# A post-norm decoder layer on one core: self-attention scores in pairs, the first tile's self-attention on whole f32 operands, and the last tile by halves

## The chip, the cores and the metric

The kernel runs on 1 core of one Trainium2 chip. The metric is the device time of one launch in microseconds. Before the change it is 304.42 us, the median of 3 runs (304.41 to 304.76).

## The reference, cut to what matters

One decoder layer on 16 sequences of 64 tokens, width 256: causal self-attention with 16 heads of 16, then cross attention with 16 query heads of 128 over 4 key/value heads (RMS norm on queries and keys), then a feed-forward layer that takes one of two experts for each token. After each of the three, the residual is added and a layer norm follows.

```python
qkv = einsum('bsd,ed->bse', x, w_qkv) + b_qkv            # 16 heads of 16
scores = einsum('bhqd,bhkd->bhqk', q, k) / sqrt(16) + causal
attn = softmax(scores); out = einsum('bhqk,bhkd->bhqd', attn, v)
x = layernorm(x + out @ w_out.T + b_out)
q = rmsnorm(x @ Wq + bq); k = rmsnorm(ctx @ Wk + bk); v = ctx @ Wv + bv   # heads of 128
x = layernorm(x + softmax(q k / sqrt(128) + mask) v @ Wo)
h0 = gelu(x @ W0a.T + b0a); h1 = relu(x @ W1a.T + b1a)
x = layernorm(x + (h0 @ W0b.T + b0b if expert 0 else h1 @ W1b.T + b1b))
```

## The kernel before, in words

**Tiles and precision.** The 1024 tokens are 4 tiles of 256 (4 sequences each). To keep f32 accuracy, each product is made of three: an operand is split into a high part (rounded by ScalarE) and a low part (what is left, by VectorE or GpSimd), and `product` (line 1235) multiplies high by high, high by low and low by high, as `SPLITS` lists them (line 52). Large operands are split into f32r parts, those of the attention products into f16 parts.

**Self-attention of a tile.** `a_project` (line 1246) makes queries, keys and values of a tile. `a_read` splits them: ScalarE writes the high parts (lines 701 to 723), VectorE the low ones (lines 889 to 911). There are four units to a tile, one for each 32 rows of the head axis (two heads and both halves). For a unit, `a_scores` (line 1283) makes 8 blocks of 128 x 64 from 32-row operands, 3 matmuls each; then come `soft_a` (VectorE, scale and causal mask, line 942), `soft_m` (VectorE, maximum, line 960), `soft_shift` (GpSimd, line 1147), `soft_exp` (ScalarE, line 755), `turn` (TensorE transposes, line 1307), `turn_read` (high on ScalarE, line 762, low on VectorE, line 986), `a_values` (line 1310, 4 blocks of 66 columns, 3 matmuls each; one more column of ones gives the sum) and `o_read` (VectorE). After four units `o_turn`, `a_split`, `a_out` and the first layer norm follow, whose result is transposed (`norm_turn`, line 1350) for the cross attention's queries, `x_query`.

**Cross attention and feed-forward.** 16 units (4 for each tile) of `x_query`, `x_squares`, `x_scores`, softmax, `x_values` and `x_out`; then `f_up` and `f_down` for each tile and expert, `norm` for the last layer norm (statistics on VectorE, power on GpSimd, scaling on ScalarE at line 822), and a store.

**Order.** Each engine has its own queue and runs it in order. `PLAN` (line 112) holds for each engine a list of steps with the times a planner gave them; `engine_order` (line 239) sorts by these times, and only the order counts. `LOADS` (line 64) does the same for the 25 staged transfers: when SP issues it, when ScalarE makes the high part, which engine makes the low part, and when. SP issues all transfers in one queue. From the seventh item on, an item is staged in one of two slots, and its transfer waits until the item two places before it has been split (line 638). TensorE's results go round through 7 PSUM banks (`bank_of`, line 468); a job waits until the engine that last reads the bank's job before has freed it (`wait_bank`, line 477).

**The start.** SP sends `xT`, then `qk` (queries' and keys' weights, 512 KB in one transfer, line 646), then `columns` and small bias rows, then `v`, `ctx` and so on. TensorE's first products need both high parts, the next ones the low part of `qk`, which GpSimd makes.

**The end.** The last job on TensorE is `f_down` of tile 3, expert 1 (24 matmuls); then VectorE adds it to the residual (line 1103), makes the statistics, GpSimd takes the power, ScalarE scales both halves (line 822), and one transfer stores 256 tokens.

```python
                    for b in range(4):
                        for i in range(2):
                            tok = slice(i * T + b * S, i * T + (b + 1) * S)
                            at = 4 * i + b
                            done = product(bank_of(job)[:, at * S:(at + 1) * S],
                                           lambda l, _: a_q[rows32, l, 4 * i + b, :],
                                           lambda l, _: a_k[rows32, l, tok], 1, True)
```

Of the kernel before, what the change touches and what calls it, by code (L numbers as in the profile page):

```python
# [29 lines left out]
D = 256  # L30
NB, S = 16, 64
TOK = NB * S
T = 256
# [20 lines left out]
HIDDEN = -1.0e30  # L54

# [9 lines left out]
    (("x", 0), 0.300, 3.343, "dve", 4.031),  # L65
    (("qk", 0), 0.780, 5.622, "pool", 6.757),
    (("v", 0), 4.140, 7.183, "pool", 10.095),
    (("ctx", 0), 4.620, 8.323, "dve", 11.007),
    (("wk", 0), 6.540, 11.029, "dve", 12.120),
    (("wv", 0), 7.020, 16.904, "pool", 18.039),  # L70
    (("aout", 0), 15.180, 20.789, "pool", 24.808),
    (("ctx", 1), 20.448, 24.817, "dve", 26.837),
    (("x", 1), 25.883, 29.379, "pool", 30.943),
    (("xo", 0), 27.552, 33.060, "dve", 34.151),
    (("xq", 0), 32.018, 36.200, "pool", 38.234),
    (("xq", 1), 35.400, 40.327, "pool", 41.462),
    (("x", 2), 40.643, 45.080, "dve", 45.769),
    (("xo", 1), 43.871, 48.054, "dve", 49.207),
    (("x", 3), 46.484, 51.813, "pool", 53.965),
    (("xq", 2), 50.456, 54.638, "pool", 55.773),  # L80
    (("ctx", 2), 55.040, 58.966, "dve", 60.205),
    (("xo", 2), 58.183, 64.657, "pool", 65.792),
    (("xq", 3), 60.920, 66.320, "dve", 68.038),
    (("xo", 3), 68.201, 72.473, "dve", 106.274),
    (("ctx", 3), 69.287, 153.891, "dve", 154.654),
    (("down", 0), 107.523, 160.050, "dve", 176.406),
    (("down", 1), 155.369, 161.998, "pool", 163.243),
    (("up", 0), 177.655, 190.856, "pool", 191.991),
    (("up", 1), 178.135, 191.805, "dve", 198.279),
# [10 lines left out]
DOWNS = [(t, e) for t in TILES for e in range(2)]  # L100

# [6 lines left out]
NORMED = ((0, 0), (0, 1), (0, 2), (1, 0), (0, 3), (1, 1), (1, 2), (1, 3), (2, 0), (2, 1), (2, 2), (2, 3))  # L108
# [5 lines left out]
        ("a_project", TILES, (6.734, 34.511, 58.841, 95.323)),  # L114
        ("a_scores", A_UNITS, (17.170, 18.084, 20.414, 25.072, 40.678, 43.008, 45.641, 49.008, 67.315, 70.353,
            77.148, 78.062, 110.985, 115.554, 120.327, 122.476)),
        ("turn", SOFT, (22.744, 26.568, 31.019, 31.931, 48.552, 50.938, 53.042, 54.729, 72.986, 78.976, 80.792,
            89.895, 90.351, 94.867, 106.752, 116.468, 125.109, 128.513, 128.969, 137.705, 141.108, 145.219,
            148.558, 159.856, 171.097, 183.590, 191.060, 210.832, 224.407, 230.056, 237.641, 244.822)),
        ("a_values", A_UNITS, (26.214, 30.406, 33.803, 34.157, 52.688, 54.224, 58.133, 58.487, 76.389, 89.541,  # L120
            94.159, 94.513, 137.351, 141.564, 144.865, 148.204)),
        ("o_turn", TILES, (39.177, 63.912, 119.871, 153.196)),
        ("a_out", TILES, (43.922, 71.267, 123.390, 158.137)),
        ("k_project", CHUNKS, (15.754, 18.998, 27.574, 41.592, 68.937, 104.475, 171.553, 177.607)),
        ("v_project", CHUNKS, (21.328, 23.200, 28.990, 32.387, 133.910, 145.675, 187.823, 189.239)),
# [102 lines left out]
            264.334, 269.772, 270.975, 272.081, 275.660, 277.597)),  # L228
        ("gate", TILES, (167.241, 223.593, 241.618, 259.781)),
        ("route", TILES, (194.336, 243.664, 254.311, 265.538)),  # L230
        ("gate_diff", ONCE, (165.588,)),
    ),
    "sp": (
        ("store", TILES, (266.073, 268.995, 280.932, 287.361)),
# [1289 lines left out]
```

## Time and profile before

| | |
|---|---|
| time, median of 3 runs | 304.42 us |
| time of the profiled execution | 302.34 us |
| its span | 300.4 us |
| mean granted TensorE clock | 0.98 |
| TensorE busy | 271.2 us, 90%, 3072 matmuls |
| TensorE weight loads busy | 251.7 us, 84% |
| VectorE busy | 230.8 us, 77% |
| ScalarE busy | 216.0 us, 72% |
| GpSimd busy | 217.9 us, 73% |

The span runs from the first to the last record; the profiled execution's own time is 1.9 us longer, for what lies around the span. All times in rows are from the start of the span. The kernel has a filling stage of some 60 us, in which weights come in and the engines wait for each other, a long stretch in which TensorE hardly rests, and a tail of some 7 us after its last matmul.

### The profile page before, as it was taken

How to read it: one execution, taken by the hardware profiler on the slowest of the kernel's cores; microseconds unless marked ns; L12 is line 12 of the kernel's file. 1: busy time of each engine (PE TensorE's matmuls, PEld its weight loads, DVE VectorE, ACT ScalarE, POOL GpSimd, SP SyncE). 2: the span in 40 equal slices, each digit the busy share in tenths (PEclk: the TensorE clock that was granted, in tenths of full speed). 3: DMA queues.
4: the chain of work that ended last, by engine and by line, in shares of the span. 5: the costliest groups of instructions: out<-in, count | busy, mean ns of one | idle time of the engine just before them, and what ended most of it. 6: DMA issues, size and time to landing. Idle time of an engine off the chain costs nothing.

```text
span 300.4 us, 8160 instructions
## 1 busy us (share of the span) xinstructions
PE 271.2 (90%) x3072; PEld 251.7 (84%) x3072; DVE 230.8 (77%) x481; ACT 216.0 (72%) x479; POOL 217.9 (73%) x231
## 2 busy tenths in 40 slices
PE   1978986899989999999999999999989999997990
PEld 1856875798979999989989989889979889997990
DVE  2577989679998998898989677685597767675652
ACT  4648786889989795849888769988848774445431
POOL 4376478846999767689879999979759996148241
PEclk9999999599999999999999999999999999999996
DMA  6932423342200002000022004000000000001102
GB/s 189 295 82 61 144 96 105 97 140 59 61 4 2 0 2 72 2 1 3 2 65 79 1 2 143 1 2 0 2 2 0 4 2 0 2 0 37 35 1 71
DMA packets 13038, 14.04 MB, mean 47 GB/s; under 512 B 2372, under 2 KB 10440, under 8 KB 13000
## 3 DMA queue, kind: packets, MB, share of 16 engines
q1 hardware_dynamic: 13000, 13.53, 15.2%
q8 instruction: 24, 0.39, 0.6%
q14 instruction: 14, 0.11, 0.1%
HBM read 12.47 MB, written 1.05 MB: 45 GB/s over the span
## 4 chain that ended last, share of the span: by engine, by line
PE 43%; POOL 14%; DVE 12%; issue 12%; ACT 11%; SPq 6%; DMA 1%; ACTq 0%; POOLq 0%; DVEq 0%
PE bank L1240 23%; PE bank_out L1448 8%; PE bank L1307 3%; PE bank L1432 3%; DVE queries L1046 2%; POOL sq_lo L1199 2%; PE bank L1265 2%; POOL scores L1142 2%; POOL q_rms L1206 2%; ACT queries L794 2%; POOL scores L1152 1%; PE bank L1323 1%; SPq L642 1%; POOL scores L1147 1%; PE bank L1356 1%
## 5 line engine op out<-in xcount | busy, mean ns | idle before, releaser
L1240 PE MATMUL bank<-acts,w_xq 128*128 128x256 f32 x384 | 50.0, 287 | 0.5 <-issue 0.5
L1448 PE MATMUL bank_out<-w_xo,attn 128*128 128x256 f32 x384 | 48.7, 282 | 0.9 <-issue 0.5
L1240 PEld LDWEIGHTS bank<-acts,w_xq 128*128 128x128 f32 x384 | 47.2, 192 | 1.4 <-issue 1.4
L1448 PEld LDWEIGHTS bank_out<-w_xo,attn 128*128 128x128 f32 x384 | 46.0, 188 | 1.3 <-issue 1.3
L1199 POOL TENSOR_TENSOR sq_lo<-sq,sq_hi 128x512 f16<-128x512 f32 x32 | 37.2, 1170 | 8.5 <-ACT sq_hi L804 8.0
L1147 POOL TENSOR_TENSOR scores<-scores,peak 128x512 f32<-128x512 f32 x32 | 33.9, 1058 | 9.8 <-DVE peak L960 9.7
L794 ACT ACTIVATE queries<-bank,cols 128x256 f16<-128x256 f32 x64 | 30.8, 481 | 2.7 <-PE bank L1240 1.8
L796 ACT ACTIVATE sq<-bank,cols 128x256 f32<-128x256 f32 x64 | 31.2, 487 | 0.0
L1046 DVE SCALAR_TENSOR_TENSOR queries<-bank,cols,queries 128x256 f16<-128x256 f32 x64 | 27.5, 475 | 4.1 <-ACT sq L796 3.8
L755 ACT ACTIVATE scores<-scores 128x512 f32<-128x512 f32 x32 | 20.0, 635 | 11.8 <-POOL scores L1147 11.7
L1206 POOL TENSOR_TENSOR q_rms<-q_ms,minus_half 128x8 f32<-128x8 f32 x16 | 26.4, 1650 | 2.7 <-DVE q_ms L1056 2.6
L1240 PE MATMUL bank<-w_a,parts 128*128 128x256 f32 x192 | 25.4, 284 | 3.2 <-issue 1.9
L762 ACT ACTIVATE probsT<-bank 128x512 f16<-128x512 f32 x32 | 19.1, 599 | 12.4 <-PE bank L1307 11.2
L1240 PEld LDWEIGHTS bank<-w_a,parts 128*128 128x128 f32 x192 | 23.9, 190 | 3.9 <-issue 3.9
L814 ACT ACTIVATE attn<-bank,value_bias 128x512 fp32r<-128x512 f32 x32 | 20.5, 681 | 7.6 <-PE bank L1432 7.5
L1240 PE MATMUL bank<-w_kv,parts 128*128 128x512 f32 x96 | 25.4, 403 | 0.3 <-DVE parts L886 0.3
L986 DVE TENSOR_TENSOR probsT<-bank,probsT 128x512 f16<-128x512 f32 x32 | 21.5, 680 | 5.0 <-ACT probsT L762 4.8
L1240 PE MATMUL bank<-acts,w_kv 128*128 128x256 f32 x192 | 25.3, 285 | 0.0
L1307 PE MATMUL bank<-ident,scores 128*128 128x128 f32 x128 | 21.1, 293 | 4.2 <-ACT scores L755 3.2
L1064 DVE SCALAR_TENSOR_TENSOR attn<-bank,value_bias,attn 128x512 fp32r<-128x512 f32 x32 | 22.5, 738 | 3.0 <-ACT attn L814 3.0
L1240 PEld LDWEIGHTS bank<-acts,w_kv 128*128 128x128 f32 x192 | 23.7, 191 | 0.6 <-issue 0.6
L960 DVE TENSOR_REDUCE peak<-scores 128x8 f32<-128x512 f32 x32 | 21.6, 676 | 3.2 <-POOL scores L1142 1.6
(132 smaller groups left out, 655.4 us busy)
## 6 DMA issues: line engine op xcount, KB each, us to landing
stage<-in_Wo SPq DMA_DIRECT2D x4, 512.0 KB, 3.8
stage<-in_Wq SPq DMA_DIRECT2D x4, 512.0 KB, 3.9
resid<-in_x SPq DMA_DIRECT2D x4, 256.0 KB, 4.5
stage<-in_WdownT SPq DMA_DIRECT2D x2, 512.0 KB, 3.7
stage<-in_WupT SPq DMA_DIRECT2D x2, 512.0 KB, 4.1
out<-resid SPq DMA_DIRECT2D x4, 256.0 KB, 2.1
stage<-in_ctxT SPq DMA_DIRECT2D x3, 256.0 KB, 3.8
stage<-in_xT SPq DMA_DIRECT2D x3, 256.0 KB, 3.0
```

Of the source, the lines that this page charges most:

```text
L794: act.activation(query_slots(queries[:, u % PAIR, 0, pair * 512:(pair + 1) * 512], e), head, ACT.Identity, bias=bias).then_inc(s_q_hi, 1)
L796: act.activation(query_slots(sq[:, pair, :], e), head, ACT.Square, bias=bias)\
L960: dve.tensor_reduce(peak[:, :], blocks(scores_of(k)), AX.X, ALU.max)\
L986: dve.tensor_tensor(pairs_of(k)[:, 1, :], bank_of(job_of("turn", k))[:, :], pairs_of(k)[:, 0, :], ALU.subtract).then_inc(freed["dve"], 1)
L1046: done = dve.scalar_tensor_tensor(at[1], blocks(bank_of(job)[:, e * T:(e + 1) * T]), cols[:, C_BQ + GH * g + h:C_BQ + GH * g + h + 1], at[ ...
L1064: dve.scalar_tensor_tensor(side_of(1, parity), blocks(bank_of(job_of("x_values", u, parity))[:, :]), value_bias[:, g:g + 1], side_of(0, pa ...
L1147: pool.tensor_tensor(at, at, each_block(peak[:, :]), ALU.subtract).then_inc(s_shifted, 1)
L1199: pool.tensor_tensor(sq_lo[:, pair, :], sq[:, pair, :], sq_hi[:, pair, :], ALU.subtract)\
L1206: pool.tensor_tensor(q_rms[:, k % DEEP, :], q_ms[:, :], minus_half[:, :], ALU.pow)\
L1240: done = pe.matmul(out_ap, still(a, c), moving(b, c), start=start and c == 0 and i == 0, stop=c == chunks - 1 and i == len(SPLITS) - 1)
L1307: done = pe.transpose(bank_of(job)[:, at], scores_of(k)[:, at], ident[:, :])
L1448: done = pe.matmul(out_bank[:, j * D:(j + 1) * D], attn_x[:, a, j, h, :], w_xo_v[:, g, b, h, :], start=g == j == h == i == 0, stop=g == XK ...
```

## The change

**Scores in pairs.** `a_scores` now handles two units (2k, 2k+1) at once, in two banks. It waits for both banks first, then the matmuls of the two units alternate: they use different 32-row groups. The same 48 matmuls are issued. `f16` splits stay, but for tile 0.

**Whole operands in tile 0** (`WHOLE = (0,)`). Queries, keys, values and transposed probabilities are kept as plain f32, and each product is one matmul of f32 by f32 instead of three of f16. ScalarE writes the queries and values, VectorE the keys; the low parts (lines 893, 902, 910 and 986 of before) fall away. `v_whole` lies in the room of `queries`, so the first cross attention unit's `q_parts` waits for `a_values` of unit 3, and GpSimd clears it ahead of its two other memsets.

**First weights in two pieces.** SP sends the queries' half of `qk` and the keys' half as two transfers, one more than before ahead of everything else; ScalarE makes the high parts in two pieces of 512 elements for each partition instead of one of 1024. The low part stays one instruction on GpSimd, and waits for both.

**Last tile by halves.** `f_down` of tile 3, expert 1 becomes two jobs `f_last` of 12 matmuls, one for each 128 tokens. For each, VectorE adds, makes the statistics and, after GpSimd's two small instructions, scales too (`last_end`); ScalarE and the bias instruction fall out of this tail. Each half has a transfer of its own.

**A new order** for all engines. Beside the above, near the start: on ScalarE the high part of `aout` comes behind the first `soft_exp` and `turn_read`; on TensorE `k_project` 3 comes before the scores of tile 1; the low part of `xq` 1 moves from GpSimd to VectorE, that of `x` 2 from VectorE to GpSimd; VectorE's `rows` comes behind `constants`.

The diff, cut to its core (the tables of times are cut to a few lines of each that show the moves):

```diff
+WHOLE = (0,)
@@ LOADS: SP issue, ScalarE high part, engine and time of the low part
-    (("qk", 0), 0.780, 5.622, "pool", 6.757),
-    (("v", 0), 4.140, 7.183, "pool", 10.095),
+    (("qk", 0), 0.780, 4.483, "pool", 6.343),
+    (("v", 0), 4.620, 7.663, "pool", 8.697),
...
-    (("aout", 0), 15.180, 20.789, "pool", 24.808),
+    (("aout", 0), 15.660, 24.432, "pool", 25.152),
...
-    (("xq", 1), 35.400, 40.327, "pool", 41.462),
-    (("x", 2), 40.643, 45.080, "dve", 45.769),
+    (("x", 2), 37.001, 42.122, "pool", 43.230),
+    (("xq", 1), 40.835, 45.018, "dve", 47.649),
@@ PLAN
-        ("a_scores", A_UNITS, (17.170, 18.084, 20.414, 25.072, 40.678, 43.008, 45.641, 49.008, 67.315, 70.353,
-            77.148, 78.062, 110.985, 115.554, 120.327, 122.476)),
+        ("a_scores", A_PAIRS, (16.887, 18.701, 42.044, 45.548, 70.793, 80.931, 114.470, 124.092)),
...
@@ SP
+                    elif ITEMS[i][0] == "qk":
+                        sp.dma_start(item_stage(i)[:, :, 0:D], item_source(i)[:, :, 0:D]).then_inc(s_q_staged, 16)
+                        sp.dma_start(item_stage(i)[:, :, D:2 * D], item_source(i)[:, :, D:2 * D])\
+                            .then_inc(s_staged[slot_of(i)[0]], 16)
...
+                elif name == "store_last":
+                    sp.wait_ge(s_last_normed, k + 1)
+                    sp.dma_start(out[(NC - 2 + k) * 128:(NC - 1 + k) * 128, :], resid[:, NC - 2 + k, :])\
+                        .then_inc(s_stored, 16)
@@ ScalarE, a_read of a whole tile
+                        for e in range(2):
+                            done = act.activation(a_q_whole[:, :, e * S:(e + 1) * S], blocks(bank_of(job)[:, :]),
+                                                  ACT.Copy, scale=cols[:, C_HEAD + e:C_HEAD + e + 1])
...
+                        for x in range(2):
+                            done = act.activation(v_half(v_whole, x), bank[half[x]], ACT.Copy)
@@ ScalarE, q_parts
+                    elif pair == 0:
+                        wait_filled(act, job_of("a_values", 4 * max(WHOLE) + 3))
@@ VectorE
+                elif name == "a_read" and k in WHOLE:
...
+                        done = dve.tensor_scalar(a_k_whole[:, part], bank_of(job + 1)[:, part], a_k_bias[:, c:c + 1],
+                                                 None, ALU.add)
...
+                elif name == "f_last":
...
+                    dve.scalar_tensor_tensor(resid[:, c, :], bank_of(job)[:, 0:D], routed[:, NT - 1, k, 1:2],
+                                             resid[:, c, :], ALU.mult, ALU.add).then_inc(freed["dve"], 1)
+                    wait_read(dve, job)
+                    dve.bn_stats(last_stats[:, k, :], resid[:, c, :]).then_inc(s_last_stats, 1)
+                    dve.wait_ge(s_last_stats, k + 1)
+                    dve.bn_aggr(last_moments[:, k, :], last_stats[:, k, :]).then_inc(s_last_moments, 1)
+                elif name == "last_end":
...
+                    dve.tensor_scalar(resid[:, c, :], resid[:, c, :], last_moments[:, k, 0:1], last_rstd[:, k:k + 1],
+                                      ALU.subtract, ALU.mult).then_inc(s_last_normed, 1)
@@ GpSimd
+            pool.memset(v_whole, 0.0).then_inc(s_whole_zero, 1)
...
+                elif name == "last_norm":
+                    pool.wait_ge(s_last_moments, k + 1)
+                    pool.tensor_scalar(last_var[:, k:k + 1], last_moments[:, k, 1:2], LN_EPS, None, ALU.add)\
...
+                    pool.tensor_tensor(last_rstd[:, k:k + 1], last_var[:, k:k + 1], minus_half[:, 0:1], ALU.pow)\
@@ TensorE, a_scores
-                            done = product(bank_of(job)[:, at * S:(at + 1) * S],
-                                           lambda l, _: a_q[rows32, l, 4 * i + b, :],
-                                           lambda l, _: a_k[rows32, l, tok], 1, True)
-                    done.then_inc(filled, 1)
+                            for unit in range(2 if k // 2 in WHOLE else 0):
+                                r = 2 * (k % 2) + unit
+                                done = pe.matmul(bank_of(job_of(name, k, unit))[:, at * S:(at + 1) * S],
+                                                 a_q_whole[32 * r:32 * r + 32, at, :],
+                                                 a_k_whole[32 * r:32 * r + 32, tok], start=True, stop=True)
...
+                            for n, (low_q, low_k) in enumerate(() if k // 2 in WHOLE else SPLITS):
+                                for unit in range(2):
+                                    r = 2 * (k % 2) + unit
+                                    done = pe.matmul(bank_of(job_of(name, k, unit))[:, at * S:(at + 1) * S],
+                                                     a_q[32 * r:32 * r + 32, low_q, at, :],
+                                                     a_k[32 * r:32 * r + 32, low_k, tok], start=n == 0, stop=n == 2)
@@ TensorE, a_values
+                            if whole(k):
+                                done = pe.matmul(bank_of(job)[:, pair * VW:(pair + 1) * VW],
+                                                 whole_pairs(k)[:, pair * 128:(pair + 1) * 128],
+                                                 v_whole[:, j, 4 * i + r, :], start=True, stop=True)
@@ TensorE, f_last
+                    product(bank_of(job)[:, 0:D], lambda l, c: hid_parts(NT - 1, 1)[:, l, c, k * 128:(k + 1) * 128],
+                            lambda l, c: w_down[:, 1, l, c, :], FC, True).then_inc(filled, 1)
```

## Rows read from the trace of the kernel before

**Rows 1.** Windows: stretch, length, busy us (instructions) PE, PEld, DVE, ACT, POOL, granted clock, DMA.

```profile
21.00:42.00 21.00, 17.19 (x167) 14.63 (x166) 16.70 (x34) 16.98 (x42) 13.90 (x14) 1.00 0.34 103
42.00:59.00 17.00, 12.91 (x165) 11.23 (x165) 14.70 (x27) 12.50 (x27) 13.16 (x14) 0.81 0.32 94
59.00:160.00 101.00, 99.33 (x1310) 93.56 (x1309) 91.18 (x199) 83.70 (x187) 79.01 (x75) 1.00 0.12 33
160.00:293.00 133.00, 127.72 (x1308) 120.35 (x1306) 94.99 (x192) 90.97 (x202) 99.75 (x115) 1.00 0.06 17
```

**Rows 2.** Windows: the half-clock stretch. Columns as in rows 1.

```profile
53.00:59.20 6.20, 5.33 (x41) 4.80 (x42) 4.01 (x7) 5.16 (x10) 4.71 (x7) 0.50 0.30 87
```

**Rows 3.** Timeline, first tile: start, us, engine, line, operation [idle before, releaser].

```profile
6.28 2.42 POOL L1117 TENSOR_TENSOR w_a<-values,w_a 128x1024 fp32r<-128x1024 f32 x1 [3.67 <-ACT w_a L699]
...
8.75 2.93 PE L1265 MATMUL bank<-acts,w_a 128*128 128x256 f32 x12 [0.36 <-POOL w_a L1117]
...
10.89 1.06 ACT L699 ACTIVATE w_kv<-stage 128x1024 fp32r<-128x1024 f32 x1 [2.71 <-DMA stage<-in_Wk]
...
13.74 1.55 PE L1240 MATMUL bank<-w_kv,parts 128*128 128x512 f32 x6
```

**Rows 4.** Timeline, 20 to 28 us: the wait for the output weights, and the next context.

```profile
20.66 0.42 SPq L646 DMA_DIRECT2D stage<-in_ctxT  x1
...
22.00 0.63 ACT L699 ACTIVATE w_a<-stage 128x512 fp32r<-128x512 f32 x1 [2.56 <-DMA stage<-in_woutT]
...
22.54 0.61 ACT L755 ACTIVATE scores<-scores 128x512 f32<-128x512 f32 x1
...
25.37 0.63 ACT L699 ACTIVATE parts<-stage 128x512 fp32r<-128x512 f32 x1 [0.87 <-PE bank L1240]
...
27.21 0.68 DVE L886 TENSOR_TENSOR parts<-stage,parts 128x512 fp32r<-128x512 f32 x1
...
27.94 3.04 PE L1240 MATMUL bank<-w_kv,parts 128*128 128x512 f32 x12 [0.29 <-DVE parts L886]
```

**Rows 5.** Groups of instructions by line and form, the whole span, VectorE.

```profile
L986 DVE TENSOR_TENSOR probsT<-bank,probsT 128x512 f16<-128x512 f32 x32 | 21.5, 680 | 5.0 <-ACT probsT L762 4.8
...
L893 DVE SCALAR_TENSOR_TENSOR a_q<-bank,cols,a_q 128x512 f16<-128x512 f32 x8 | 5.6, 746 | 1.3 <-ACT a_q L709 1.1
```

**Rows 6.** Chain of waits, pieces: start, us, what: four f32 transposes of 128 columns.

```profile
32.16 0.44 PE bank L1375 x4
```

**Rows 7.** Timeline, TensorE: the transposes that let the first x_query start.

```profile
54.99 1.12 PE L1356 MATMUL bank<-ident,resid 128*128 128x128 f32 x4 [0.71 <-ACT resid L822]
```

**Rows 8.** Timeline, TensorE: one unit of self scores and what is next.

```profile
71.71 0.87 PE L1240 MATMUL bank<-a_k,a_q 32*128 32x64 f16 x24
72.51 0.87 PE L1240 MATMUL bank<-keys,queries 128*128 128x64 f16 x24
```

**Rows 9.** Chain of waits, pieces: twelve matmuls of x_values, alternating between two row halves.

```profile
104.84 0.76 PE bank L1432 x12
```

**Rows 10.** Windows, line 1432 alone: 20 ns at the start of an x_values.

```profile
86.12:86.14 0.02, 0.02 (x2) 1.00 0.00 0
```

**Rows 11.** Timeline, TensorE: first of 16 one-column matmuls, and what comes behind them.

```profile
90.29 0.17 PE L1401 MATMUL bank<-onebf,sq_hi 128*128 128x1 bf16 x1
...
90.70 1.54 PE L1448 MATMUL bank_out<-w_xo,attn 128*128 128x256 f32 x11
```

**Rows 12.** Timeline, the tail.

```profile
293.10 0.87 DVE L1103 SCALAR_TENSOR_TENSOR resid<-bank,routed,resid 128x256 f32<-128x256 f32 x2 [2.00 <-PE bank L1240]
294.01 0.75 DVE L1025 BATCH_NORM_STATS2 stats<-resid 128x6 f32<-128x256 f32 x2
294.80 0.25 DVE L1030 BATCH_NORM_AGGREGATE moments<-stats 128x2 f32<-128x6 f32 x2
...
295.45 0.71 POOL L1164 TENSOR_TENSOR ln_rstd<-ln_var,minus_half 128x2 f32<-128x2 f32 x1
...
296.80 1.09 ACT L822 ACTIVATE resid<-resid,ln_bias,ln_rstd 128x256 f32<-128x256 f32 x2 [4.56 <-POOL ln_bias L1168]
```

More of the change, by code:

```diff
@@ L90 @@
+    (("xo", 3), 71.515, 78.154, "dve", 109.728),
+    (("ctx", 3), 73.791, 148.909, "dve", 149.586),
+    (("down", 0), 110.988, 161.112, "dve", 177.394),
+    (("down", 1), 151.403, 162.569, "pool", 163.719),
+    (("up", 0), 178.655, 191.464, "pool", 192.614),
+    (("up", 1), 179.135, 192.921, "dve", 194.877),
 )
@@ new lines @@
+        ("a_values", A_UNITS, (25.135, 31.693, 34.521, 35.069, 53.730, 56.214, 61.465, 61.819, 80.172, 93.896,
+            97.594, 98.352, 141.614, 141.968, 146.514, 149.412)),
+        ("o_turn", TILES, (40.208, 67.450, 119.070, 154.344)),
+        ("a_out", TILES, (43.857, 73.764, 125.407, 159.226)),
+        ("k_project", CHUNKS, (15.495, 20.515, 27.451, 40.652, 71.664, 109.027, 172.445, 175.111)),
+        ("v_project", CHUNKS, (21.907, 23.743, 29.092, 33.129, 136.435, 147.312, 188.476, 189.868)),
@@ L271, with jobs_of @@
     "x_query": ("dve",) * 2, "x_squares": ("dve",), "x_scores": ("dve",), "x_values": ("dve",) * 2,
-    "f_up": ("act",), "f_down": ("dve",),
+    "f_up": ("act",), "f_down": ("dve",), "f_last": ("dve",),
 }
+def jobs_of(name, k):
+    if name == "a_project" and k in WHOLE:
+        return "act", "dve", "act"
+    if name == "turn" and k < NA and k // 4 in WHOLE:
+        return ("act",)
+    return STAGE_JOBS.get(name, ())
 READS = {"a_read": "a_project", "turn_read": "turn", "k_turn_read": "k_turn", "k_read": "k_project",
@@ L594, in v_half, with whole, split_no, splits_before @@
             return tile[half[x], :, :, x * HW:x * HW + 2 * SD]
+        def whole(k):
+            return k < NA and k // 4 in WHOLE
+        def split_no(k):
+            return sum(not whole(u) for u in SOFT[:PLACE[k] + 1])
+        def splits_before(t):
+            return sum(u not in WHOLE for u in range(t))
+        def whole_pairs(k):
+            return probsT[:, PLACE[k] % PAIR, :, :].rearrange("p l n -> p (l n)").bitcast(f32)
         def pairs_of(k):
@@ L859, in _ @@
             dve.memset(onebf[:, :], 1.0).then_inc(s_made, 1)
+            dve.wait_ge(s_whole_zero, 1)
+            for x in range(2):
+                done = dve.memset(v_whole[half[x], :, :, x * HW + 2 * SD], 1.0)
+            done.then_inc(s_whole_ones, 1)
             dve.wait_ge(s_v_ones, 1)
@@ L982, in _ @@
                     done.then_inc(freed["dve"], 1)
-                elif name == "turn_read":
-                    dve.wait_ge(s_pt_hi, PLACE[k] + 1)
+                elif name == "turn_read" and not whole(k):
+                    dve.wait_ge(s_pt_hi, split_no(k))
                     dve.tensor_tensor(pairs_of(k)[:, 1, :], bank_of(job_of("turn", k))[:, :],
@@ L1477, in _ @@
                     done.then_inc(filled, 1)
+                elif name == "f_last":
+                    job = job_of(name, k)
+                    wait_item(pe, "down", 1)
+                    pe.wait_ge(s_hid, max(UPS.index((NT - 1, 1, f)) for f in range(2)) + 1)
+                    wait_bank(pe, job)
+                    product(bank_of(job)[:, 0:D], lambda l, c: hid_parts(NT - 1, 1)[:, l, c, k * 128:(k + 1) * 128],
+                            lambda l, c: w_down[:, 1, l, c, :], FC, True).then_inc(filled, 1)
 def kernel(x, ctx_2048, mask_1xSxS2_ff0, L0_attn_w_qkv, L0_attn_b_qkv, L0_attn_w_out, L0_attn_b_out,
```

359 lines of the change are left out of this document (207 added, 152 removed).

## The prediction

> **What bounds the kernel now.** I read the windows first, then the timeline where the windows show idle time, then the chain for prices. From 59 to 160 us TensorE is busy 99.3 of 101 us, and from 160 to 293 us 127.7 of 133 [rows 1]: there its own work sets the pace, and a microsecond taken off it is nearly one off the end. VectorE is close behind in the first of the two, 91.2 of 101. Before 59 us it is otherwise: TensorE rests 3.8 us between 21 and 42 and 4.1 us between 42 and 59 [rows 1], and behind its pauses it runs at 1.2 GHz from 53 to 59.2 (granted clock 0.50) [rows 2]. There chains through all engines decide. Behind the last matmul, at 293.1, comes a pure chain of small steps [rows 12].
>
> **First weights in two pieces.** GpSimd starts the low part at 6.28, right behind ScalarE's copy of 1024 elements, and TensorE's second products start when it is done, at 8.75 [rows 3]. A copy of 1024 takes 1.06 [rows 3], of 512 0.63 [rows 4]. The keys' half lands no earlier than the whole did (copy from about 5.2), so its copy ends at 5.8 instead of 6.2, and GpSimd and TensorE move up by 0.4. But SP issues one transfer more (0.42 [rows 4]) ahead of all others, and ScalarE's copy of `Wk` at 10.89 did wait for its transfer [rows 3]: it moves down by 0.4, its low part with it, to about 13.6, and `k_project` 0, which started at 13.74 [rows 3], finds TensorE free at 13.3 and waits to 13.6. Left: 0.1 us. The first products, over a microsecond earlier, gain nothing beyond it, since the second wait for GpSimd. GpSimd's added memset is hidden in the 3.67 us it idled before 6.28 [rows 3]; were that gone it would cost at most some 2.4 us, which is what GpSimd took for as many elements of a subtraction [rows 3].
>
> **The first tile.** ScalarE's first `soft_exp` ran at 22.54 because the copy of `aout` stood ahead of it and waited 2.56 us for its transfers [rows 4]. In the new order it stands behind, so exp and turn of unit 0 can come some 3 us earlier. What is late next is `ctx` 1: its transfer leaves at 20.66 behind the eight of `aout` and was there by 24.5, since the copy at 25.37 waited its last 0.87 us for TensorE [rows 4]. Now it is there at about 24.9; copy 0.63 to 25.6; exp 1, queued behind it, 0.61 to 26.2; turn 1 0.44 [rows 6] to 26.7, while VectorE makes the low part; then `k_project` 2. It started at 27.94 [rows 4]: 1.2 us gained.
>
> VectorE loses the low parts: two of queries at 0.75 and four of probabilities at 0.68 [rows 5], 4.2 us, beside those of keys (replaced by a plain add) and values. It was busy 16.7 of 21 us between 21 and 42 [rows 1]. That shortens tile 0's chains, but not tile 1's: there `a_read` is as before, and the low part of `xq` 1 now comes to VectorE ahead of the first layer norm, whose transposes, at 54.99 behind ScalarE's scaling [rows 7], open the way to `x_query`. So I take 0.8 of the 1.2 us as what is left at 59. Its ends: 0.4 lost (SP's later transfers and the moved low part), and 3.5 gained (1.2, and up to half of the 5.3 us busy at half clock [rows 2], 2.7, less rounding, if TensorE rests less there). The new wait of the first `q_parts` for `a_values` 3 costs nothing: tile 0's values precede even its first layer norm, and `x_query` comes behind that norm [rows 7].
>
> **The price of a whole f32 product** is in no row. Tile 0 had 3 x 48 matmuls at 0.80/24 = 0.033 us [rows 8], 4.8 us. Lower bound: an f32 matmul costs what an f16 one does, 48 x 0.033 = 1.6. The nearest row is an f32 transpose, 0.44/4 = 0.11 us [rows 6]: 5.3 us. Upper bound: four part-products at that price, 0.44 us: 21.1 us. I take 0.11, the same kind of operand: 0.5 us more on TensorE, hidden in the 3.8 us it rests there. The f32 transpose, 128 columns in 0.11 us, runs at half the pace of one column each cycle. The Trainium skill (FP8 and Floating Point Precision, TensorE Precision Notes) says that true FP32 takes four passes through the array; no product in this trace shows it, and on 64 columns at 2.4 GHz that would be an estimated 0.107 us without its loads, which leaves the sum as it is.
>
> **Scores in pairs.** One unit holds TensorE 0.80 us (71.71 to 72.51) [rows 8]; two cost 1.60. `x_values` alternates between two row halves as the new scores do between two row groups: its matmuls start two within 20 ns [rows 10], and 12 matmuls of 256 columns take 0.76 us [rows 9], where one after another they would need 12 x 0.107 = 1.28. So a pair of units costs between 0.80 (full overlap) and 1.60 (none). I take 0.85, near the row of the same mechanism: 0.75 saved for each pair. Four of the eight pairs lie behind 59 us (tiles 2 and 3): 3.0 us. The other four lie where chains decide: nothing. Of the 3.0 I take 2.0, as VectorE, 90% busy there, keeps its work, and a pair needs two banks at once, both held until both `soft_a` are done. What is queued behind that wait is all of TensorE's further work.
>
> **The tail.** Before, from 293.10: two adds 0.87, statistics 0.75 and 0.25, GpSimd's sum, power 0.71 and bias, scaling 1.09, done at 297.89 [rows 12]. After: the first half is out of the way 1.5 us earlier; the second takes one add 0.44, statistics 0.38 and 0.13, variance 0.23 (the row's gap from 295.05 to 295.45), power 0.55 to 0.71, no bias (the gap of 0.64 from 296.16 to 296.80 is gone), one scaling on VectorE 0.3 to 0.55 (half of 1.09 at most), and some 0.35 in gaps: 2.4 to 2.8 instead of 4.79. I take 2.3 gained (2.0 to 2.4). The transfer behind it stays, 2.5 us to the end of the span.
>
> **Sum:** 0.8 + 2.0 + 2.3 = 5.1 us. The profiled execution, 302.34 (span 300.4, 1.9 around it), would become 297.2. It was 2.1 under the median of the runs, 304.42; I let that stand, and predict 304.4 - 5.1 = 299.3.
>
> **The rivals.**
> A, the forecast, 0.46: 299.3, by its own terms 298 to 301.
> B, the pair does not overlap, 0.13. For it: small matmuls have a floor of their own. Sixteen one-column matmuls took 90.29 to 90.70, 0.41 us [rows 11], 0.026 each, little less than the 0.033 of 64 columns. If each matmul kept it, a pair would cost 48 x 0.026 = 1.25 and save 0.35, four of them 1.4, two thirds of it 0.9: 300.4. The Trainium skill (TensorE: Matmul & The Clock Gate, "Wait — 56ns, not 53.3ns?") states such a floor, about 25 ns from start to start however small N is; by it the change gains little here. Against it: two starts within 20 ns [rows 10].
> C, the start gains its upper end, 3.5 instead of 0.8: TensorE's pauses at 42 to 53 close and the half clock goes; pairs give their 3.0. 295.6, 0.15. For it, VectorE's 4.2 us; against it, the pairs take work from TensorE just there, and so lengthen its pauses.
> D, the middle gives it back: the whole order is new, and pairs wait for two banks. Start and pairs net to nothing, only the tail stays: 302.1; with a further 2 us of new waits 304.1. 0.18, a quarter of it within 0.2% of before.
> E, the other side, 0.08: whole products are dear. Place: scores and values of tile 0, 15 to 36 us. At 0.44 each they need 21.1 instead of 4.8 us, 16.3 more, less 3.8 us of rest there: 12.5 lost against 5.1 gained, 311.8. It decides from 48p - 4.8 = 3.8 + 5.1 on, that is p = 0.285 us. Against it: the transpose's 0.11 [rows 6].
>
> That the change does not do what it says is in B for the pairs; for the tail I see no way.
>
> **Range and chances.** 0.2% (0.6 us) is about what a measurement of this kernel can tell from no change. Faster: A, B, C and three quarters of D, 0.87; within 0.2%: 0.05; slower: E, 0.08 (rounded, D's edge among it). The range leaves out E, half of C's lower side and D's worst: 296.0 to 302.8.
>
> **What would show it.** Right: a window at a pair of tile 2 with 48 matmuls in about 0.85 us; 16 whole products in 1.8 us or less; exp 0 before 20 us; `k_project` 2 near 26.7; the first `x_query` near 58; last matmul at 290.3, 2.5 us from there to the end of the last scaling. Wrong: pairs at 1.25 us or more (B); TensorE's rest before 59 halved (C) or grown past 8 us, or idle of over 10 us between 59 and the last matmul (D, 7 now); whole products over 0.28 us (E).

## The result and the profile after

The changed kernel takes 291.35 us, the median of 4 runs (289.93 to 292.33), against 304.42 (300.88 to 304.76, 4 runs) of the kernel before: a ratio of 0.959, interval 0.951 to 0.967. In a later comparison on one chip, which the ledger below goes by, it was 291.42 (291.10 to 291.87, 6 runs) against 302.91 (301.81 to 305.31, 11 runs), ratio 0.962 (0.959 to 0.965): 11.5 us. The ratios leave out executions in a slower state of the chip, which the medians take in: one of 12 in the run e4 below, three of 12 in e14. The prediction had 299.3, and 296.0 as its lower end. The direction was right, the size was not: the kernel came out 4.65 us under the range.

| | before | after |
|---|---|---|
| profiled execution, its span | 302.34, 300.4 us | 292.33, 290.4 us |
| TensorE busy, matmuls | 271.2 us, 3072 | 270.0 us, 3024 |
| VectorE busy | 230.8 us | 227.6 us |
| first `x_query` starts | 58.89 us | 59.40 us |
| from there to the end of the last matmul | 234.17 us | 226.15 us |
| from the end of the last matmul to the end of the span | 7.4 us | 4.8 us |

The windows of the changed kernel (columns as in rows 1), the first four against [rows 1]:

```profile
21.00:42.00 21.00, 20.08 (x130) 17.41 (x129) 14.95 (x31) 15.25 (x40) 13.24 (x13) 0.95 0.30 92
42.00:59.00 17.00, 12.41 (x169) 9.81 (x168) 15.56 (x29) 12.69 (x28) 13.06 (x15) 0.75 0.36 109
59.00:160.00 101.00, 98.85 (x1332) 93.04 (x1332) 92.50 (x205) 85.79 (x194) 82.67 (x80) 0.99 0.14 39
160.00:285.55 125.55, 124.43 (x1290) 118.58 (x1284) 93.75 (x188) 88.26 (x197) 97.04 (x112) 1.00 0.05 14
59.40:285.55 226.15, 222.88 (x2616) 211.22 (x2614) 185.86 (x391) 173.65 (x390) 179.67 (x190) 1.00 0.09 25
```

And of the kernel before, the stretch that answers to the fifth:

```profile
58.89:293.06 234.17, 227.23 (x2616) 214.02 (x2614) 186.25 (x390) 174.67 (x389) 178.87 (x189) 1.00 0.08 24
```

Both last rows hold the same number of matmuls, 2616. The changed kernel's stretch is 8.0 us shorter: TensorE's rests fell from 6.9 to 3.3 us, its busy time by 4.4. (The ends of matmuls are modelled in the profile, so the sum is firmer than its split into rest and busy time.) The start gave nothing (the first `x_query` is half a microsecond later in this profile), the tail gave its part. Between 160 us and the last matmul TensorE now rests 1.1 us, where it rested 5.3. The largest two of those rests in the kernel before (timeline, TensorE):

```profile
219.46 0.71 PE L1240 MATMUL bank<-w_a,parts 128*128 128x256 f32 x4 [1.30 <-DVE parts L1078]
```

```profile
269.13 4.56 PE L1240 MATMUL bank<-acts,w_kv 128*128 128x256 f32 x36
...
275.56 1.67 PE L1240 MATMUL bank<-w_a,parts 128*128 128x256 f32 x12 [1.87 <-issue]
```

For the second the profile names no releaser. It ends 0.1 us behind VectorE's low part of the hidden values, which itself had waited for GpSimd, where they stood behind three steps of a layer norm (271.61 to 273.75):

```profile
274.36 1.09 DVE L1078 TENSOR_TENSOR parts<-k_raw,parts 128x512 fp32r<-128x512 f32 x1 [2.11 <-POOL parts L1223]
```

Self scores, those of tile 0 on whole f32 operands and a later pair on f16, two of tile 0's units of values, and TensorE's granted clock (timeline, then windows, changed kernel):

```profile
15.86 3.40 PE L1426 MATMUL bank<-a_k,a_q 32*128 32x64 f32 x64
19.19 4.61 PE L1367 MATMUL bank<-w_kv,parts 128*128 128x512 f32 x12
23.64 0.60 PE L1449 MATMUL bank<-ident,scores 128*128 128x128 f32 x4
...
28.05 3.30 PE L1367 MATMUL bank<-w_kv,parts 128*128 128x512 f32 x12 [0.43 <-DVE k_raw L1016]
...
35.34 1.90 PE L1465 MATMUL bank<-queries,probsT 128*128 128x66 f32 x16
37.04 1.68 PE L1395 MATMUL bank<-acts,w_a 128*128 128x256 f32 x12
...
72.41 0.87 PE L1434 MATMUL bank<-a_k,a_q 32*128 32x64 f16 x48
73.21 1.66 PE L1367 MATMUL bank<-w_kv,parts 128*128 128x512 f32 x6
```

```profile
9.00:20.00 11.00, 11.00 (x103) 10.27 (x104) 7.00 (x11) 5.64 (x14) 3.99 (x3) 1.00 0.75 231
20.00:23.00 3.00, 3.00 (x8) 2.30 (x7) 1.28 (x2) 0.63 (x1) 2.75 (x5) 0.50 0.40 115
50.70:60.90 10.20, 7.91 (x51) 6.60 (x52) 8.93 (x20) 7.09 (x13) 8.62 (x10) 0.50 0.32 96
```

A pair holds TensorE 0.80 us (72.41 to 73.21), as long as one unit did [rows 8]. Tile 0's 32 products of scores hold it 3.33 us (15.86 to 19.19), 0.104 each; each is shown as two matmuls. A product of values, on all 128 rows and 66 columns, takes twice that: 8 in 1.70 us (35.34 to 37.04), 0.21 each.

The end (timeline, changed kernel), against [rows 12]:

```profile
285.59 0.48 DVE L1211 SCALAR_TENSOR_TENSOR resid<-bank,routed,resid 128x256 f32<-128x256 f32 x1 [0.27 <-PE bank L1367]
...
286.57 0.18 DVE L1216 BATCH_NORM_AGGREGATE last_moments<-last_stats 128x2 f32<-128x6 f32 x1
...
286.85 0.28 POOL L1293 TENSOR_SCALAR last_var<-last_moments 128x1 f32<-128x1 f32 x1 [0.55 <-DVE last_moments L1216]
...
287.21 0.57 POOL L1296 TENSOR_TENSOR last_rstd<-last_var,minus_half 128x1 f32<-128x1 f32 x1
...
287.81 0.41 DVE L1221 TENSOR_SCALAR resid<-resid,last_moments,last_rstd 128x256 f32<-128x256 f32 x1 [0.76 <-POOL last_rstd L1296]
```

From the last matmul (285.55) to the end of the last scaling: 2.67 us, before 4.83 (293.06 to 297.89). From there to the end of the span: 2.15 us, before 2.55, so the store of half as many tokens is 0.4 us shorter too.

### The profile page after: what moved, and what is told of

It is laid out like the page before. It is cut to its first block, busy times and chain, and to the rows that moved or that the text cites. A ratio compares the mean times of both kernels' runs of the same rounds, so it can differ in the third digit from the quotient of the medians.

```text
span 290.4 us, 8052 instructions
## 1 busy us (share of the span) xinstructions
PE 270.0 (93%) x3024; PEld 251.8 (87%) x3024; DVE 227.6 (78%) x477; ACT 212.6 (73%) x476; POOL 217.9 (75%) x232
## 4 chain that ended last, share of the span: by engine, by line
PE 77%; POOL 9%; ACT 6%; issue 3%; DVE 2%; DMA 1%; SPq 0%; POOLq 0%; ACTq 0%; DVEq 0%
PE bank L1367 40%; PE bank_out L1594 15%; PE bank L1449 5%; PE bank L1578 4%; PE bank L1395 3%; POOL sq_lo L1326 2%; PE bank L1502 1%; DMA values<-in_wqkvT 1%; PE bank L1465 1%; POOL q_rms L1333 1%; PE bank L1426 1%; PE bank L1469 1%; POOL scores L1266 1%; PE bank L1547 1%; PE bank L1521 1%
## 5 line engine op out<-in xcount | busy, mean ns | idle before, releaser
L1326 POOL TENSOR_TENSOR sq_lo<-sq,sq_hi 128x512 f16<-128x512 f32 x32 | 37.8, 1188 | 8.2 <-ACT sq_hi L883 8.2
L1143 DVE SCALAR_TENSOR_TENSOR queries<-bank,cols,queries 128x256 f16<-128x256 f32 x64 | 27.3, 473 | 3.6 <-ACT sq L875 3.3
L1333 POOL TENSOR_TENSOR q_rms<-q_ms,minus_half 128x8 f32<-128x8 f32 x16 | 27.7, 1733 | 2.1 <-DVE q_ms L1153 2.1
L1367 PE MATMUL bank<-w_kv,parts 128*128 128x512 f32 x96 | 27.2, 425 | 0.5 <-DVE k_raw L1016 0.4
L1367 PEld LDWEIGHTS bank<-w_a,parts 128*128 128x128 f32 x192 | 23.9, 191 | 0.2 <-issue 0.2
L1367 PEld LDWEIGHTS bank<-w_kv,parts 128*128 128x128 f32 x96 | 18.1, 200 | 5.1 <-issue 1.5
L1395 PE MATMUL bank<-acts,w_a 128*128 128x256 f32 x96 | 15.9, 322 | 6.8 <-ACT w_a L753 5.8
```

Of the source, the lines that this page charges most:

```text
L1143: done = dve.scalar_tensor_tensor(at[1], blocks(bank_of(job)[:, e * T:(e + 1) * T]), cols[:, C_BQ + GH * g + h:C_BQ + GH * g + h + 1], at[ ...
L1326: pool.tensor_tensor(sq_lo[:, pair, :], sq[:, pair, :], sq_hi[:, pair, :], ALU.subtract)\
L1333: pool.tensor_tensor(q_rms[:, k % DEEP, :], q_ms[:, :], minus_half[:, :], ALU.pow)\
L1367: done = pe.matmul(out_ap, still(a, c), moving(b, c), start=start and c == 0 and i == 0, stop=c == chunks - 1 and i == len(SPLITS) - 1)
L1395: done = pe.matmul(to, w_qkv[:, int(step == 1), q, col:col + 128], acts[:, int(step == 2), q, tile], start=step == c == q == 0, stop=which ...
```

## The experiments

Where a gain in microseconds is named, it is against the kernel before of the same call.

**The code against the order.** The change edits the code and, with it, the written order of every engine. Two kernels have one without the other.

```diff
# e3_order_only: the kernel before
-PLAN, LOADS (its own)
+PLAN, LOADS (of the changed kernel; a pair becomes two adjacent units, f_last an f_down)
```

> The kernel before with nothing but the new order of all engines (two units of scores one behind the other, three f16 matmuls for each product in every tile, one transfer for the first weights, the old tail). Theory 1 (the order closes the rests behind 59 us): rests near 3 us, about 3.5 us faster than before: 300.5 to 301. Theory 2 (the order is neutral): within 1 us of before, 304.

294.47 us against 302.46, ratio 0.974 (0.970 to 0.978): 8.0 us from the order alone, in which the two low parts that change their engine are counted.

```diff
# e4_old_order: the changed kernel
-PLAN, LOADS (its own)
+PLAN, LOADS (of the kernel before, its steps mapped to pairs and halves)
```

> The changed kernel's code (pairs, whole tile 0, first weights in two pieces, last tile by halves) in the order of before, each pair at the place of its first unit. Theory 1: pairs and tail gain 3.2 + 2.2, the rests behind 59 us stay near 7 us: 304.4 - 5.4 = 299. Theory 2 (the pairs close the rests): 295. My forecast of before, which took the order as neutral, says the same as theory 1.

304.05 us, ratio 1.004 (1.001 to 1.007): all the code's edits together gain nothing in the old order, each pair standing where its first unit stood. The row of its windows, then the timeline at the first pair of tile 3, VectorE's step that it waits for, and windows around it:

```profile
59.09:295.71 236.62, 225.70 (x2616) 212.10 (x2614) 187.69 (x393) 174.34 (x389) 178.82 (x190) 0.99 0.08 24
```

```profile
123.73 0.60 PE L1480 MATMUL bank<-ident,heads_out 128*128 128x128 f32 x4
126.31 0.87 PE L1434 MATMUL bank<-a_k,a_q 32*128 32x64 f16 x48 [1.98 <-DVE scores L1039]
```

```profile
125.48 0.68 DVE L1039 SCALAR_TENSOR_TENSOR scores<-bank,causal_sb 128x512 f32<-128x512 f32 x1
```

```profile
124.00:127.00 3.00, 1.02 (x51) 0.82 (x49) 2.57 (x6) 2.46 (x12) 1.04 (x1) 1.00 0.00 0
127.00:133.00 6.00, 6.00 (x68) 5.27 (x60) 4.43 (x9) 3.24 (x6) 3.57 (x4) 0.72 0.01 3
```

The pair waits 1.98 us for a bank that VectorE's scale and mask of an earlier unit (125.48 to 126.16) still reads; a step behind another pair waits 0.87 for the same line. TensorE rests 10.9 us behind the first `x_query`, 4 more than before. Behind the rest of 1.98 us its granted clock falls, to 0.72 in the mean of 127 to 133 us: 1.7 us lost there. So the stretch from the first `x_query` on is 236.62 us, 2.4 longer than before, in spite of the pairs, and the 2.5 us that the tail gives up to the end of the span go into it. The Trainium skill (TensorEngine Tiling (Array Packing), Gotcha 1: PSUM Pressure) says that "Row tiling increases PSUM pressure"; by that rule this wait was to be looked for, and this row shows one of 1.98 us. The second unit of a pair also stands earlier here than in the old order (with its first), so e4 tells of this way of putting pairs into that order, and not of every way.

**Where the order's gain lies.** The kernel before's code, with one order up to a step on every engine and the other behind it: cut at the first `x_query` (about 58 us), at the eleventh (about 160), and at about 259.

```diff
# e8_old_start, e9_new_start, e12_old_to_160, e13_new_to_160, e14_old_to_260
-ORDER = {engine: engine_order(engine) for engine in PLAN}
+ORDER = {engine: first(engine) up to the cut + then(engine) without what has been} 
```

> The kernel before, in its old order up to the first x_query and in the new order from there. By the two traces (234.2 us from the first x_query to the end of the last matmul in the old order, 227.1 in the new; the first x_query at 58.9 and 57.7), theory 1 puts nearly all of the order's 8 us behind the first x_query: about 7 faster than before. Rival (the rests behind come from how the start leaves the engines): 1 to 3 faster.

294.86 us against 302.37, ratio 0.971 (0.967 to 0.975): 7.5 us.

> The reverse: the kernel before in the new order up to the first x_query and in the old order from there. Theory 1: about 1 us faster than before. Rival (the new start closes the later rests): 5 to 7 faster.

303.25 us, ratio 0.999 (0.995 to 1.003). The 7.5 us lie behind the first `x_query`, and the windows from there to the last matmul, of e8 and e9, say the same, 226.9 against 233.9 us:

```profile
58.07:285.01 226.94, 224.49 (x2617) 212.98 (x2614) 185.18 (x388) 173.77 (x390) 179.68 (x189) 1.00 0.08 25
57.02:290.97 233.95, 226.95 (x2617) 213.73 (x2615) 185.68 (x388) 175.32 (x390) 179.33 (x189) 1.00 0.08 24
```

The start's new order does nothing measurable by the times, though in the profiles the first `x_query` comes at 57.0 to 57.7 us in the kernel before's code with the new start (e3, e9, e13) and at 58.1 to 58.9 with the old one. The profiled execution of e9 was one of its fastest (300.87 us, mean granted clock 0.984); eight of the twelve had a mean clock of 0.967 or 0.968 and took 303.05 to 304.69. Why the clock is lower in those no run shows.

> The kernel before with its own order up to the eleventh x_query (about 160 us) and the new order behind it. All of the new order's 7.5 us lies behind the first x_query. Theory (the gain is TensorE's rests, of which 5.3 of 6.9 us lay behind 160 us in the profile of before): most of the gain stays, 4 to 5.5 us, so about 297.5 to 298.5, ratio about 0.984, and the rests at 218 and 274 us are gone. Rival (the gain lies where the pairs and the early cross-attention are ordered anew, between 59 and 160 us): 301 or more, ratio 0.995 or above.

298.81 us against 302.91, ratio 0.987 (0.983 to 0.991): 4.1 us.

> The reverse of the run that kept the old order to 160 us: the kernel before with the new order up to the eleventh x_query and its own order behind it. Theory (the new order's gain is a sum of rests closed at many places, and the stretches add up): the new order whole gave 7.5 to 8 us and its part behind 160 us 4.1, so this gives 3.4 to 4 us, about 299 against a kernel before of 302.7, ratio about 0.988. Rival (a stretch pays only together with the one behind it, since work moved ahead is met by rests later): less than 1.5 us, ratio 0.995 or above.

299.42 us against 302.19, ratio 0.992 (0.989 to 0.995): 2.8 us. The two parts make 6.9 of 7.5 to 8.0, so they nearly add up. The windows of e3, e12 and e13, from the first `x_query` to the last matmul:

```profile
57.67:284.78 227.11, 224.66 (x2616) 213.15 (x2614) 185.02 (x388) 173.59 (x390) 179.57 (x189) 1.00 0.09 25
```

```profile
58.41:288.05 229.64, 226.17 (x2616) 213.97 (x2614) 186.33 (x390) 174.00 (x389) 179.90 (x189) 1.00 0.08 25
```

```profile
57.44:289.27 231.83, 225.89 (x2616) 213.63 (x2614) 184.73 (x388) 174.18 (x390) 178.43 (x189) 1.00 0.08 24
```

Rests are 6.9 us in the kernel before, 2.5 in e3, 3.5 in e12 and 5.9 in e13; e13 keeps the old rests of 1.30 and 1.86 us, shifted by some 4 us. The busy time falls too, by 2.6 us in e3, with the same matmuls: 0.7 of it is in self scores, whose units now stand side by side, 0.5 in transposes of probabilities, the rest scattered.

> The kernel before with its own order up to about 259 us of the trace and the new order behind it, where nothing on TensorE but the place of three feed-forward and norm steps changes. Theory (TensorE's rest of 1.87 us at 273.69 waits for ScalarE's late copy of a hidden part, and the new order closes it): that rest is gone and the kernel is 1.5 to 2 us faster, about 300.9, ratio 0.994. Rival (a closed rest is met by another one further on): within 0.5 us of the kernel before.

303.16 us against 302.19, ratio 1.003 (1.000 to 1.006): my theory fell. Where the kernel before rests, this one does not:

```profile
270.10 4.48 PE L1415 MATMUL bank<-acts,w_kv 128*128 128x256 f32 x36
274.42 0.60 PE L1531 MATMUL bank<-ident,resid 128*128 128x128 f32 x4
274.78 3.12 PE L1415 MATMUL bank<-w_a,parts 128*128 128x256 f32 x24
```

but some 12 us ahead of the place of the old rest (261.1 us, where that began at 273.7) one has opened that waits for a bank which a late residual add reads:

```profile
262.91 0.83 PE L1415 MATMUL bank<-acts,w_kv 128*128 128x256 f32 x5 [1.80 <-DVE resid L1278]
```

1.80 for 1.87. A rest closed at one place came back at another; e12, whose new order begins 100 us earlier, keeps neither.

**Pairs and whole products.**

```diff
# e5_serial_split: the six f16 pairs; e1_serial: all eight
-for block: for unit in range(2): product     # the two units alternate
+for unit in range(2): for block: product     # one unit after the other, the first handed on when it is done
```

> The changed kernel; tile 0's whole products still alternate between the two units, but the f16 matmuls of the six other pairs run one unit after the other. Theory 1 (an alternating pair costs 0.80 us, one after the other 1.4 to 1.5 us): the four pairs behind the first x_query add 2.4 to 2.8 us, the first x_query stays near 59.4 us: about 294. Rival (alternating is worth nothing where TensorE sets the pace, and what was lost with all pairs one after the other was lost in tile 0 alone): 291.4.

292.70 us against 302.37, ratio 0.963 (0.959 to 0.968); the changed kernel had 0.962 (0.959 to 0.965), so by the times the six alternating pairs are worth too little to tell. By the windows the stretch behind the first `x_query` is 1.5 us longer than the changed kernel's 226.15:

```profile
59.46:287.15 227.69, 225.17 (x2616) 213.62 (x2614) 186.17 (x391) 173.75 (x390) 179.89 (x190) 1.00 0.08 25
```

TensorE has 2.3 us more to do there, and rests 0.8 less: a third of what a pair saves turns into rest. These stretches repeat well from profile to profile: 225.65 to 226.08 us in e6, e7, e10 and e11, whose pairs alternate, 227.9 in e1, whose pairs do not.

> The changed kernel, but the matmuls of a pair's two units one unit after the other instead of alternating (same order of all steps, same waits, same matmuls). Theory 1 (alternating units in different row groups run at once, 0.8 us saved for each pair where TensorE sets the pace, and the rests of TensorE behind 59 us were closed by the new order): a split pair takes about 1.5 us instead of 0.80, the four behind 60 us add 3 us, TensorE's rests between its first x_query and its last matmul stay near 3 us: about 294.5. Theory 2 (the pairs also closed the rests, the order being neutral): the rests go back to about 7 us too: about 298. Theory 3 (alternating is worth nothing): 291.4.

299.46 us against 302.46, ratio 0.989 (0.984 to 0.993). Against e5, whose ratio was 0.963, only the scores of tile 0 differ, and they cost 7 us. Timeline, then windows:

```profile
15.54 8.24 PE L1428 MATMUL bank<-a_k,a_q 32*128 32x64 f32 x64
...
49.21 1.47 PE L1432 MATMUL bank<-a_k,a_q 32*128 32x64 f16 x48
50.61 0.66 PE L1517 MATMUL bank<-ident,k_raw 128*128 128x128 f32 x4
```

```profile
15.54:17.50 1.96, 1.96 (x22) 1.96 (x22) 0.69 (x1) 1.96 (x8) 0.86 (x1) 1.00 0.77 230
17.50:21.00 3.50, 3.50 (x34) 3.50 (x33) 2.74 (x4) 0.87 (x3) 3.26 (x4) 0.75 0.24 63
21.00:23.72 2.72, 2.72 (x16) 2.60 (x14) 0.69 (x1) 0.00 (x0) 2.60 (x3) 0.50 0.34 118
```

One after the other, a whole product takes 0.18 us at the full clock (22 matmuls, 11 products, in 1.96) and 0.34 at the half; the 32 take 8.2 instead of 3.3 us, and the first `x_query` starts at 65.0, 5.6 later than in e5, so none of the 4.9 us more on TensorE was hidden. This is the place at which rival E could have come true: alternating keeps the product of scores at 0.104. An f16 pair, one unit after the other, takes 1.40 us (49.21 to 50.61), not 1.60.

```diff
# e2_split0 (and, with the transfer below, e7_split0_one_piece)
-WHOLE = (0,)
+WHOLE = ()
+VectorE makes tile 0's low parts again, each when its operands are there; GpSimd clears one buffer less
```

> The changed kernel with tile 0 on f16 splits like the other tiles (WHOLE empty; its low parts on VectorE put where their operands come free). If the whole products of tile 0 help the start through VectorE's 4 us: x_query later by 1 to 3 us, about 293 to 294. If what they cost TensorE (64 instructions in 3.4 us, and the half clock from 19.9 to 23.3 us behind them) eats it: the half clock at 20 us is gone, and the time is 290 to 291.5.

291.23 us against 302.46, ratio 0.963 (0.959 to 0.968): tile 0 on whole operands or on f16 splits, as fast.

```diff
# e6_one_piece: the changed kernel
-sp.dma_start(queries' half); sp.dma_start(keys' half); two copies by ScalarE, two semaphores
+sp.dma_start(qk); one copy, one semaphore
```

> The changed kernel with the first weights in one transfer and one copy again, the order kept. My forecast of before: the two pieces give 0.1 us, so 291.4 to 291.6. Rival 1 (TensorE's earlier first products were worth 0.4 us or more): 291.8 or above. Rival 2 (the transfer more on SP's queue costs what it delays): 290.5 to 291.

290.49 us against 302.37, ratio 0.958 (0.954 to 0.963): the two pieces gain nothing. In this profile the granted clock stays full up to 51.5 us, and the first tile runs as forecast (timeline, ScalarE's first exp, then TensorE):

```profile
19.48 0.63 ACT L818 ACTIVATE scores<-scores 128x512 f32<-128x512 f32 x1 [2.41 <-POOL scores L1251]
```

```profile
18.20 3.02 PE L1352 MATMUL bank<-w_kv,parts 128*128 128x512 f32 x12
21.06 0.60 PE L1431 MATMUL bank<-ident,scores 128*128 128x128 f32 x4
...
26.55 2.99 PE L1352 MATMUL bank<-w_kv,parts 128*128 128x512 f32 x12 [1.11 <-DVE k_raw L1003]
```

**The tail, and what is left without the start's parts.**

> The changed kernel itself, beside the other three on one chip, so that differences of about a microsecond between them can be read. Every theory: 291 us, between 290 and 292.5, about 0.960 of the kernel before.

291.42 us, as told above.

```diff
# e11_old_tail: the changed kernel
-f_last, last_end, last_norm, store_last by halves of the last tile
+f_down, norm, norm_end, store as for the other tiles
```

> The changed kernel with the last tile's end undivided, as before. Theory (the tail gives what its chain shows, 4.83 us in the profile of before against 2.67 after): 2.2 us more than the changed kernel in the same call, about 293.4; from the end of the last matmul to the end of the last scaling 4.8 us. Rival (the halves only move the last matmuls later, so that half of it is given back): 1 us more or less, about 292.3.

293.03 us (292.30 to 294.77), ratio 0.968 (0.965 to 0.972): 1.6 us over the changed kernel of the call. The spread takes in the 2.2 of the chain. Windows up to its last matmul, and the last scaling:

```profile
58.80:284.88 226.08, 222.77 (x2616) 211.10 (x2614) 184.81 (x388) 173.80 (x390) 179.74 (x189) 1.00 0.08 25
```

```profile
288.61 1.09 ACT L896 ACTIVATE resid<-resid,ln_bias,ln_rstd 128x256 f32<-128x256 f32 x2 [4.56 <-POOL ln_bias L1282]
```

From 284.88 to 289.70 it is 4.82 us, as the theory said, against 2.67, and the stretch ahead is the changed kernel's to 0.1 us: the halves do not make TensorE's part longer, so the rival is out.

> The changed kernel with the first tile's self-attention back on f16 splits and the first weights in one piece: only the pairs, the halves of the last tile and the new order are left. Theory (neither part does anything for the time): within 1 us of the changed kernel, 290 to 292, at best half a microsecond under it. Rival (one of them carries part of the gain): 293 or more.

290.32 us (288.97 to 291.54), ratio 0.958 (0.955 to 0.962), the least of all kernels tried, and 1.1 under the changed kernel of the call; the intervals touch, so it is no slower, and perhaps faster. In windows:

```profile
56.71:282.36 225.65, 222.43 (x2617) 210.63 (x2615) 186.13 (x392) 174.07 (x390) 179.85 (x190) 1.00 0.08 25
```

Behind the first `x_query` it is the changed kernel to 0.5 us; the difference is its start at 56.71. The changed kernel's own two profiles start at 59.40 and 58.75, e6 at 57.39: what varies among these kernels lies ahead of `x_query`.

## Why the prediction missed, step by step

**The ledger.** Of 11.5 us: order alone 7.5 to 8.0 (e3, e8), tail 1.6 by the times, 2.2 by the chain (e11), alternating f16 pairs about 1.5 (e5, by its windows), start 0 (e2, e6, e9). That makes 10.6 to 11.7.

**The step that failed** is the one sentence that cost the new order at nothing behind 59 us: I read 99.3 of 101 and 127.7 of 133 [rows 1] as work that sets the pace, took a microsecond off it as one off the end, and left the remaining 1.7 and 5.3 us of rest, 7 in all, as they were. I named that rest only as a sign of trouble if it grew, never as something that a new order could close. The order alone closed it to 2.5 (e3; 3.3 in the changed kernel) and shortened TensorE's busy time by 2.6 with the same matmuls: 7.1 us of the stretch in the traces, 7.5 to 8.0 by the times. What was at hand: the two largest rests of the kernel before wait for work that is elsewhere late in a queue, not for a resource that is full (VectorE is busy 95.0 of 133 us behind 160). Even half of them would have put the forecast 3.5 us lower. No rival had a gain from the middle; C's 295.6 was the farthest on that side, and its gain lay in the start, where nothing came.

**The base** was the next error. I let the profiled execution's 2.1 us under the median stand and took the sum from 304.42; four later comparisons gave 302.2 to 302.9 for the same kernel. From there the same sum gives 297.5.

**First weights in two pieces,** 0.1 gained: nothing came, and for another reason than the two 0.4 that were to cancel. ScalarE copied the keys' half right behind the queries', from 5.71 to 6.34, and not by 5.8; so GpSimd's low part began at 6.42 instead of 6.28, and the second products start at 8.83 instead of 8.75 [rows 3]. e6 without the pieces is no slower.

**The first tile,** 0.8 gained: not in the changed kernel's profile. ScalarE's exp did move ahead, from 22.54 to 20.45, short of "before 20". But its transposes, which would pass it on, stand behind 12 matmuls of projections in the new order, and those took 4.5 us (19.19 to 23.64), most of it at the half clock, instead of about 3.0: 23.64, where they were at 23.21. `k_project` 2 was at 28.05, not 26.7, behind VectorE's `k_raw`, a wait that my step did not have. In e6, whose clock stayed full, the same 12 took 2.9 us, exp was at 19.48, `k_project` 2 at 26.55 (behind `k_raw` too) and the first `x_query` at 57.39. So the chain of the step held in that one profile; in the changed kernel's the half clock broke it, and by the times nothing of it is to be seen (e9).

**The whole product,** 0.11 by the f32 transpose: 0.104 measured for the 32 products of scores, 0.21 for the 16 of values. That makes about 6.8 us for the 48 instead of 5.3, 1.5 under-sized, and it too was lost in rests or in a start that gained nothing. The choice of row was good for the scores, the reason only half so: the price holds because two row groups alternate, and is 0.18 where they do not (e1). E's threshold of 0.285 was too high: in e1 the mean of the 48 is about 0.24 us, half-clock stretch included, and it cost 7 us. E let 3.8 us of work hide in rests between 21 and 42 us; the changed kernel, with its products at 0.14 in the mean, has 0.9 of them left. The Trainium skill (FP8 and Floating Point Precision, TensorE Precision Notes) gives four passes, by which I had estimated 0.107 on 64 columns; a product on one row group took 0.18 (e1), above that estimate, and stands in the trace as two matmuls, so no row here shows four.

**The pair,** 0.85: 0.80 measured, B is out, and with it the floor of one small matmul as a bound here: 48 starts in 0.80 us are 17 ns apart, where the 16 one-column matmuls started 26 ns apart [rows 11]. Of the 0.80 us saved against two units apart, 0.2 comes from the two standing side by side (1.40), which the new order gives by itself (e3), and 0.6 from alternating. The discount was right: of 2.3 us less work on TensorE (e5) 1.5 reach the stretch, two thirds, as taken. The wait for two banks that I named as D's mechanism is real (e4), but only in the old order: no pair behind 59 us waits in the new one. So D's premise "the whole order is new" pointed the wrong way.

**The tail,** 2.3: 2.16 by the chain, 1.6 by the times. Right but for the transfer, which was to stay and became 0.4 us shorter.

## What to carry to other kernels

A stretch in which the engine that sets the pace was 97% busy still gave 3% to a new order (7.1 of 234.2 us). When a change brings a new order for all engines, that is a part with a price of its own: list the rests of the bounding engine, what each waits for, and whether that is late or full. Don't price them one by one, though: a rest closed by itself came back 12 us earlier at nearly the same length (e14), while an order made anew over 100 us kept it closed. And a code edit that is to pay in such a kernel must be measured in an order made for it: put into the old one, the pairs made the stretch longer (e4).

## What the runs showed of the hardware that was not expected

The granted clock fell to 0.50 at 19.9 us in the changed kernel, for 3.4 us, though TensorE had not rested since 9 us and had just run the 64 whole matmuls (the windows above). In e5, e10 and e11 it did the same, and in e1 it fell in the middle of them, for 10.2 us, but in e6 with the same products it did not. Nor are they needed for it: e2 and e14, without whole products, show such stretches too (26.4 to 33.3 and 23.9 to 27.3 us), there behind rests of TensorE of 1.7 and 2.5 us. What decides it stays open.

The later half-clock stretch was 6.8 us long in most profiles, and 10.2 in those of the changed kernel, e1, e5, e11 and e13, though e10 is the changed kernel once more and had 6.8. That is not what moved its first `x_query` from 59.40 to 58.75: the difference is there at `k_project` 0 already, behind ScalarE's copy of `Wk`, whose transfer landed 4.6 us after its issue in one and 4.0 in the other (timeline, changed kernel, then e10):

```profile
11.78 1.06 ACT L758 ACTIVATE w_kv<-stage 128x1024 fp32r<-128x1024 f32 x1 [3.20 <-DMA stage<-in_Wk]
...
14.38 1.55 PE L1367 MATMUL bank<-w_kv,parts 128*128 128x512 f32 x6
```

```profile
11.19 1.06 ACT L758 ACTIVATE w_kv<-stage 128x1024 fp32r<-128x1024 f32 x1 [2.57 <-DMA stage<-in_Wk]
...
13.75 1.55 PE L1367 MATMUL bank<-w_kv,parts 128*128 128x512 f32 x6
```

Alternating between two row groups divides the time of both kinds of scores by the same 1.7: f16 pairs from 1.40 us, one unit after the other, to 0.80, and whole f32 products from 0.18 to 0.104.
